# Five maxima and two thirds of a V projection moved ahead of the first scores, two fills moved to GpSimd

**Profiler page.** How to read it: one execution, slowest core, us unless ns; L and a number is a source line. 1 busy time by engine, 2 the same in 40 slices (tenths; PEclk the granted TensorE clock), 3 DMA queues, 4 the chain that set the end, 5 groups by cost and what they waited for, 6 DMA issues and landing times. The chain is left out here.

```text
span 1069.1 us, 36159 instructions
## 1 busy us (share of the span) xinstructions
PE 953.4 (89%) x15724; PEld 604.4 (57%) x15724; DVE 641.4 (60%) x917; ACT 616.0 (58%) x870; POOL 378.5 (35%) x517
## 2 busy tenths in 40 slices
PE   4167999999999988899965799999999999969998
PEld 3034666666666666455431466666666666735544
DVE  5766666666666665353336466666666666534643
ACT  6154666667666766354322466766667676643543
POOL 2745544554455500021004255544555444000000
PEclk8579999999999999899986899999999999989999
DMA  9885766667676634334514564665456663112342
GB/s 237 185 228 151 195 172 186 185 172 196 176 189 160 177 101 110 105 114 143 144 47 131 152 147 118 165 155 145 123 138 161 147 142 89 43 30 85 108 129 84
DMA packets 126132, 151.38 MB, mean 142 GB/s; under 512 B 23216, under 2 KB 112121, under 8 KB 125522
## 3 DMA queue, kind: packets, MB, share of 16 engines
q1 hardware_dynamic: 124110, 148.39, 52.0%
q10 hardware_dynamic: 1236, 0.45, 0.2%
q0 software_dynamic: 624, 0.17, 0.2%
HBM read 71.35 MB, written 0.67 MB: 67 GB/s over the span
## 5 line engine op out<-in xcount | busy, mean ns | idle before, releaser
L910 DVE TENSOR_REDUCE mx<-ring 120x2 f32<-120x1000 f32 x372 | 446.2, 1199 | 238.4 <-PE ring L639 238.3
L889 ACT ACTIVATE e_sb<-wide 128x896 f32<-128x896 f32 (+1 forms) x384 | 351.9, 917 | 200.8 <-PE wide L673 170.3
L696 PE MATMUL bank<-e_sb,v_sb 128*32 128x168 f32 (+1 forms) x3072 | 192.0, 320 | 4.7 <-issue 2.1
L639 PE MATMUL ring<-shared,q_all 64*56 64x500 bf16 x1488 | 152.4, 399 | 31.7 <-DVE mx L910 20.6
L673 PE MATMUL wide<-q_all,shared 64*128 64x56 bf16 x6144 | 152.0, 187 | 4.3 <-DMA q_all<-shift_sb 4.2
L1685 DVE TENSOR_TENSOR u_all<-ffb,e_sb 128x448 f32<-128x448 f32 x128 | 77.5, 638 | 122.7 <-DMA e_sb<-gate_scratch 95.1
L597 PE MATMUL bank<-ctx_sb,w_k 128*128 128x250 f32 x364 | 128.7, 440 | 8.3 <-DMA ctx_sb<-in_ctx_t 6.0
L1148 POOL TENSOR_TENSOR k_f<-k_f,k_hi 128x500 f32<-128x500 f32 x93 | 108.7, 1169 | 75.6 <-ACT k_f L847 69.3
L673 PEld LDWEIGHTS wide<-q_all,shared 64*128 64x128 bf16 x6144 | 109.4, 95 | 37.8 <-DMA q_all<-shift_sb 4.9
L608 PE MATMUL bank<-w_v,ctx_sb 128*128 128x128 f32 (+1 forms) x696 | 125.5, 305 | 0.0
L1473 PE MATMUL wide<-u_all,w_sb 128*128 128x448 f32 x256 | 117.0, 544 | 3.8 <-DVE u_all L1685 3.8
(11 more groups left out here) (207 smaller groups left out, 744.9 us busy)
## 6 DMA issues: line engine op xcount, KB each, us to landing
shared<-k_hi SPq DMA_DIRECT2D x288, 125.0 KB, 3.2
shared<-k_mid SPq DMA_DIRECT2D x192, 125.0 KB, 3.0
ctx_sb<-in_ctx_t SPq DMA_DIRECT2D x31, 750.0 KB, 5.4
shared<-k_lo SPq DMA_DIRECT2D x96, 125.0 KB, 3.2
mask_sb<-in_mask SPq DMA_DIRECT2D x102, 109.4 KB
ffb<-in_fw SPq DMA_DIRECT2D x32, 256.0 KB, 3.5
w_sb<-in_fw SPq DMA_DIRECT2D x32, 256.0 KB, 2.6
e_sb<-gate_scratch SPq DMA_DIRECT2D x32, 224.0 KB, 3.5
```

Source lines behind the costliest of these rows:

```text
L639: m = nc.tensor.matmul(dst[64 * pp:64 * pp + S, h, 0:TK], q_all[side, 2 * i + pp, q0:q0 + S], k_stack[side, b % NK, 2 * i + pp, cols], sta ...
L696: nc.tensor.matmul(acc[32 * j:32 * j + 32, 0:3 * S], v_sb[0:keys(c), b % 2, c, j, 0:32], e_sb[0:keys(c), c % 3, 4 * S * j:4 * S * j + 3 * ...
L889: nc.scalar.activation(e_sb[0:keys(c), c % 3, :].rearrange("k (p h q) -> k p h q", h=2, q=S), wide[c % 2][0:keys(c), :, 0:4 * TR].rearrang ...
L910: nc.vector.tensor_reduce(out=mx[0:64 + S, b % 2, n // 4, n % 4, :], in_=ring_at(k)[0:64 + S, :, 0:TK], axis=AX, op=ALU.max).then_inc(s["r ...
```

**Old kernel.**

| what | value |
|---|---|
| median of three runs | 1080.73 us (1074.5 to 1082.87) |
| the profiled execution | 1070.91 us, span 1069.1 us |
| TensorE busy | 953.4 us (89%) |
| VectorE busy | 641.4 us (60%) |
| ScalarE busy | 616.0 us (58%) |
| GpSimd busy | 378.5 us (35%) |
| reductions of the maxima (line 910) | 446.2 us, 372 of them, 1199 ns each |
| granted TensorE clock, mean | 0.949 of full speed |

**Reference program.**

```python
Q, K, V = heads(x_n @ Wq), heads(ctx @ Wk), heads(ctx @ Wv)   # 16 heads of 8
attn = softmax(scale * Q @ K.T + mask)                         # 56 x 1500 for each head
x = x + tanh(g) * merge(attn @ V)                              # layer 1 also has an output matrix
x = x + tanh(g) * experts(norm(x))
```

**Change tried.** In both layers two of the three parts of V(1) are projected ahead of the first maximum of batch 0, the third behind its tenth step; step 0 of batch 1's maxima stands ahead of the turn of the shift and steps 1 to 4 behind it, all ahead of the first scores. Chunks 0 to 4 of batch 0 then carry one step each. ScalarE's copies of V(1) and VectorE's reductions follow that order. In the first layer the fills of slots 1 and 2 of `k_stack` run as memsets on GpSimd, ahead of its work for batch 1, and no longer on ScalarE.

```diff
             def max_steps(b, c):
 
-                if b == 0 and c < AHEAD:
-                    return [(1, 2 * c), (1, 2 * c + 1)]
                 b1, n = divmod(STEPS * (b + 1) + AHEAD + c, STEPS)
                 return [(b1, n)] if b1 < B else []
...
                 def start(masked):
+                    pe.wait_ge(s["q_scaled"], 4 if L == 0 else 3)
+                    for f in range(2):
+                        if f == 0 and ctx_count(1):
+                            pe.wait_ge(s["ctx_in1"], ctx_count(1))
+                        for half in range(2):
+                            v_proj(pe, 1, f, half, wide[1][:, f, :], None)
                     if L == 0:
                         pe.wait_ge(s["v_copied"], 3)
-                    else:
-                        pe.wait_ge(s["q_scaled"], 3)
                     pe.wait_ge(s["q_near_stacked"], 16 * TERMS)
                     pe.wait_ge(s["q_ones_near"], 32)
                     for n in range(STEPS):
@@ -813,11 +815,13 @@
                             for half in range(2):
                                 k_proj(pe, 1, th, half, aux,
                                        (s["k_f_ready"], k_count(1, th)) if k_count(1, th) else None)
+                        if n == 10:
+                            for half in range(2):
+                                v_proj(pe, 1, 2, half, aux, (s["k_f_ready"], k_count(2)))
+                    max_scores(pe, 1, 0, masked)
                     turn_shift(pe, 0, 0).then_inc(s["shift_turned"], 1)
-                    for f in range(3):
-                        for half in range(2):
-                            v_proj(pe, 1, f, half, (aux, wide[1][:, 0, :], wide[1][:, 1, :])[f],
-                                   (s["k_f_ready"], k_count(2)))
+                    for n in range(1, AHEAD):
+                        max_scores(pe, 1, n, masked)
...
                     for b in range(KEYS_MADE, 2):
+                        if b == 1 and L == 0:
+                            pool.wait_ge(s["compare_reduced"], PIECES)
+                            for i in (1, 2):
+                                nc.gpsimd.memset(k_stack[:, i, :, :].rearrange("p h k -> p (h k)").bitcast(F32), BF16_ONES)\
+                                    .then_inc(s["filled"], 1)
                         for th in range(TH):
                             split(b, th)
...
                         stack_q_ones(act, slice(0, QA), s["q_ones_near"])
-                        fill(1)
+                    for f in range(2):
+                        act_v(act, 1, f, wide[1][:, f, :])
                     for th in range(TH):
                         act_k(act, 1, th, aux)
-                    if L == 0:
-                        fill(2)
+                    act_v(act, 1, 2, aux)
                     nc.scalar.activation(warm[:, :], ones_f[:, 0:1], ACT.Exp)
                     act.wait_ge(s["shift_turned"], 1)
                     copy_shift(act, 0)
                     send_shift(act, 0)
-                    for f in range(3):
-                        act_v(act, 1, f, (aux, wide[1][:, 0, :], wide[1][:, 1, :])[f])
...
                     dve_shift(dve, 0)
+                    for n in range(AHEAD):
+                        dve_max(dve, 1, n)
                     dve_queries(dve, q_far, slice(QA, NTOK), 3, 2)
```

**After the run.** Run time went down by 0.55%.

The changed kernel takes 1071.33 us (median of 20 runs, 1064.94 to 1077.07); the kernel before takes 1076.85 us in 20 runs (1068.03 to 1084.73). The ratio is 0.9945, with a 95% interval of 0.9925 to 0.9965: about 5.9 us less (3.8 to 8.1). The profiled execution of after took 1069.69 us. That of before had been one of its shortest, 1070.91 us, so the two spans differ by 1.2 us only. The stages therefore have to be compared from a common mark near each start.

A forecast was written before the change was run, and what follows sets the result against it. After each attention layer's start-up, where the change acts, TensorE was taken to be always busy. Second layer 17.5 - 11 - 0.5 = 6 us gained, first layer 0: 1080.7 - 6 - 0 = about 1074.5 us, between 1066 and 1081.

The forecast's parts named there:

- Five chunks with two maxima each took 17.5 us and with one each should take 11.: Second layer, batch 0: one maximum a chunk takes 8.9 us at the upper clock, some 12 at first lower; 11 counted against 17.5.
- The maxima ahead take V(1)'s place, and chunk 0 starts at most about 1 us later.: Second layer: five maxima replace V(1)'s 5 us during the shift's DMA; chunk 0 starts between 593.8 and 595, 0.5 us counted.
- In the first layer SyncE's queue sets batch 1's start, so the gain there is 0.: First layer: SyncE's DMA issues run without pause and batch 1's shift lands at 107.45; gain 0, perhaps 1 us lost.
- TensorE reaches chunk 7 some 7 us earlier and waits: First layer: the five chunks shrink, so TensorE is some 7 us earlier at chunk 7, then waits; gain 0.
- Nothing there moves: First layer: SyncE's queue still reaches K(2) at 87.78, batch 2's first maximum starts at 95.66, batch 1's shift lands at 107.45.
- rival of 1084 us: Both layers: far queries behind five maxima delay SyncE's queue 3 us, K(2) is late, low clock eats the rest; no separate chance.
- The fills: First layer, GpSimd: an estimated 5.2 us per fill, two ending near 56.6, 0.9 us after K(1)'s first split, off the queue's path.

**Why the prediction was right.**

Times "behind the flag" are counted from a small matmul at the start of each layer that finds the mask's flag; K(2) is the stack of keys of batch 2.

**The main cause: in the second layer, five maxima of batch 1 no longer stand between the first scores, but in the wait ahead of them that V(1) left free.** From chunk 0 to chunk 5 the layer took 13.15 us instead of 17.54, and chunk 0 started at about the same time. With the change in the second layer alone the kernel took 1070.58 us against 1077.94 (ratio 0.9933, 0.9897 to 0.9970); in the first layer alone it took 1078.97 (0.9997, 0.9972 to 1.0023). Of the 5.9 us measured (0.9945 of 1076.85, interval 3.8 to 8.1), the prediction had 6, all from the second layer, and none from the first. The forecast of 1074.5 us (its sum gives 1074.7) was taken off a median of three runs, 1080.73; over 20 runs the kernel before took 1076.85, and so the changed one is 3.2 us below the forecast.

That the gain fits to 0.1 us is luck. The sum took the five chunks too short by 2 us and left out a gain of 1 us behind them, the traces scatter by as much, and two steps on the first layer failed without the total showing it.

**Five chunks with two maxima each took 17.5 us and with one each should take 11.** Right in kind, mis-sized: the sum had 11 us, between 8.9 and 12, and the five took 13.15 us instead of 17.54 (14.2 and 14.6 in the traces of two other kernels with this second layer). Chunks 0 and 1 took 3.0 and 4.2 us. The clock was at half speed until past 603 us, by the stretches of the changed kernel (granted clock third from the end):

```profile
590.00:597.00 7.00, 2.32 (x17) 0.63 (x17) 4.49 (x4) 0.25 (x1) 0.29 (x2) 0.50 0.95 269
597.00:603.00 6.00, 4.19 (x47) 1.95 (x44) 4.69 (x6) 1.83 (x2) 0.00 (x0) 0.50 0.49 122
603.00:609.00 6.00, 6.00 (x114) 3.44 (x113) 3.35 (x3) 3.88 (x6) 2.86 (x3) 0.79 0.45 114
609.00:615.00 6.00, 5.57 (x118) 3.31 (x118) 4.14 (x5) 4.29 (x7) 4.48 (x5) 1.00 0.64 170
```

Besides, VectorE split the far queries in front of the reduction of step 5, filled by 599.38 and reduced from 600.83, which the sum didn't count. With that split put ahead of the five maxima the five chunks took 11.3 us, but chunk 0 started 1.7 us later. A further 1.06 us came between chunks 5 and 9, since chunk 5 no longer waits for a second step. So in this pair of traces the second layer is 4.7 us ahead at chunk 9, and not 6. Over all traces, from the flag to the turn of batch 2's shift, it is 5.6: a mean of 82.3 us in four kernels with the new order in that layer, 87.9 in two with the old.

**The maxima ahead take V(1)'s place, and chunk 0 starts at most about 1 us later.** Right, and the pair of runs with one move each shows that it is the heart of the change. Chunk 0 came 0.8 us later behind the flag, and about 1 us earlier in the traces of two other kernels with this second layer. With the maxima moved and V(1) left where it was, it came 3.4 us later and the ratio was 0.9989 (0.9959 to 1.0019). With V(1) moved and the maxima left, TensorE idled 6.92 us, the five doubled chunks took 21.3 us at the lower clock instead of 17.5, and the kernel was slower, 1.0036 (1.0008 to 1.0065). The prediction had no price for that. The Trainium skill, TensorE: Matmul & The Clock Gate, Part 1, says that the gate follows how busy the array has been of late and knows half and full speed. By that rule a stretch of 7 us with one small matmul in it could not bring the clock back, and the trace agrees: 0.50 from 588 us, ahead of the idle 6.92 us, to 626.

**In the first layer SyncE's queue sets batch 1's start, so the gain there is 0.** The cause was right: with 13 loads of weights issued behind batch 1's part of that queue batch 1 started 4.6 us earlier. And with the far queries split ahead of the maxima TensorE came to chunk 7 3.6 us earlier than in the changed kernel, waited 6.05 us there, and batch 1 started no earlier. Two steps inside it failed. The first is "TensorE reaches chunk 7 some 7 us earlier and waits". It came to chunk 7 at 54.1 us behind the flag instead of 51.9, later and not earlier. The first maximum of batch 1 had waited 4.54 us for the third bf16 part of K(1) to land, the following four took 1.9 to 2.0 us each at the lower clock (0.50 from 71 to 79 us), and so chunk 0 started 35.6 us behind the flag instead of 30.8. The wait at chunk 7 was only 2.4 us. The timeline of the changed kernel at the first maximum of batch 1:

```profile
70.41 0.63 PE L637 MATMUL ring<-shared,q_all 64*56 64x500 bf16 x4 [4.54 <-DMA shared<-k_lo]
```

The second is "Nothing there moves": the queue came to K(2) 48.4 us behind the flag, against 46.0 before (and 47.0 in a second trace with the old first layer), and batch 1 started at 68.2 us, against 65.6 (and 66.9). The queue had stood 2.5 us on VectorE's split of the far queries, the cost that the prediction had only in its rival of 1084 us. But with that split moved forward the wait vanished (6.56 to 4.10 us) and batch 1 started no earlier, 68.4 us behind the flag against 68.2; in that trace the 13 loads took 2.7 us longer to issue. What the first layer loses or gains is below what these runs resolve.

**The fills.** Forecast 5.2 us each and 0.9 us late; measured 5.10 each, and they ended as the next split's input came, at no cost.

**Left open.** The kernel with the far queries ahead of the maxima measured 0.9894 (0.9851 to 0.9937), less than the full change. Its profiled execution was one of the slowest of its six, and its trace doesn't show where the time went.

**What to carry to other kernels.**

Work moved into a wait pays only if what stood there moves out as well, and work moved out of a wait can cost time though nothing waited for it, as the engine is then left at half clock: test both halves apart before crediting either. Ask of each stage what ends it: the same edit was worth some 5 to 7 us where TensorE and VectorE set the pace, and nothing that could be measured where a queue of DMA issues did. When that queue is the limit, putting some of its entries further back moves the delay to a later batch unless there is slack for it.

**What the runs showed of the hardware.**

TensorE's clock did not come back by itself once scores ran again. With V(1) moved alone it stayed at 0.50 over four stretches of 6 us in which TensorE was busy for 4.5 to 5.1 us each with waits for reductions between. In the changed kernel a stretch of 6 us that was busy throughout, from 603 us on, came at 0.79 and the next at 1.00; with the second layer alone changed such a stretch, from 605 us on, was still at 0.50 and the next at 0.99. Nor do waits alone keep the clock down: in the kernel before the doubled chunks, busy for 3.93 us of the 6 from 600 us on, came at 0.88. What these runs show is the price: the same five doubled chunks took 17.5 us where the clock came back during them, and 21.3 where it did not.

The issues of the same 13 small loads on SyncE took 6.6 us in one kernel (84.94 to 91.56) and 9.3 us in another (82.80 to 92.14). In the second, one of them took 1.89 us where it took 0.42 in the first: entries of such a queue have no fixed price.

```profile
89.73 1.89 SPq L1117 DMA_DIRECT2D bet<-in_beta  x1
91.67 0.43 SPq L1117 DMA_DIRECT2D tie<-in_tie_in  x1
```
